# Flipping the attention output from PSUM into SBUF instead of in place, with its division and second flip moved later on VectorE

## The chip, the cores and the metric

The kernel runs on one core of a Trainium2 chip. Its time is the device time of one execution in microseconds (us), as the median of several runs. One more execution was recorded by the profiler, and all rows below come from that one.

## What is computed

Two layers of cross-attention follow one another. Each has 16 batch elements, 128 queries and 128 context rows of width 256, 32 query heads on 8 key/value heads, head width 8. All data are float32.

```python
q = x @ Wq + bq                  # 128 x 256, 32 heads of 8
k = ctx @ Wk + bk                # 128 x 64, 8 heads of 8
v = ctx @ Wv + bv
scores = einsum(q, k) / sqrt(8) + mask        # 4 query heads share one k head
attn = softmax(scores)
out = einsum(attn, v) @ Wo + bo
x = layernorm(out + x) * gamma + beta         # input of the next layer
```

## The kernel before

The work is cut into 32 units u, one for each layer and batch element: u = 0 to 15 are layer 0, u = 16 to 31 are layer 1. Every engine has its own program, written out by hand as a loop over phases t, and in phase t it works on several units at once. The order inside a phase is the order of the calls in the code. Engines wait for each other on semaphores alone.

TensorE (PE) runs `phase(t)`: eight slots, kv = 0 to 7, each with `scores` of unit t (four matmuls into one of three banks `s_bank`, query rows down, for the row maximum) and `scoresT` of a key/value head that lies LAG = 15 slots back (one matmul into `t_bank`, transposed and with the maximum already subtracted through three extra rows of `q_stack`). Between the slots stand the rest of the unit's matmuls: `probs_v` (probabilities times v, in two halves of eight matmuls, each on 32 columns of the array), `transpose_max`, `project` (q, k and v of unit t+3), `project_out` (the output projection of unit t-3) and in the phases where layer 0 hands over to layer 1 `transpose_y`.

VectorE (DVE) takes the maximum of every `s_bank` (`maximum(t, kv)`, L433 before, L434 after). Between those it runs small steps: `flip_o` transposes the attention output in 32x32 blocks, `reciprocal` inverts the sums of the softmax, which lie in column 8 of every 16, `normalise` multiplies, `flip_attn` transposes 32x32 blocks again into `attnT`, the weights of `project_out`. `max_rows` splits the transposed maximum of unit t-1 into three bf16 parts (`max_parts`), which a DMA on SyncE's queue carries into `q_stack` (`load_max_rows`); `scoresT` of that unit's head 0, in slot 7, waits for it. `residual` adds `x_bo` and takes the statistics, `variance` ends them in the next phase.

ScalarE (ACT) takes the exponentials (`exp`, L346), GpSimd (POOL) does the layer norm of unit t-4 (`rstd`, `normed`, `scaled`, then `y` or `x_sb`), then `x_bo` (L324) and the bf16 split of q and k (L186, L187, L189), one after the other. All of its operands lie in SBUF.

The bank limit that ties TensorE to VectorE: `scores` number n waits until the maximum number n - 3 is done. The semaphore `flip_step` counts four steps of a unit on VectorE: flip_o 1, reciprocal 2, normalise 3, flip_attn 4.

Of the kernel before, what the change touches and what calls it, by code (L numbers as in the profile page):

```python
# [6 lines left out]
F32 = mybir.dt.float32  # L7
# [6 lines left out]
P = 128  # L14
LAYERS, BATCH, L, S, D = 2, 16, 128, 128, 256
HEADS, KV, HD = 32, 8, 8
# [18 lines left out]
MAXT_STEPS, FLIP_STEPS, NORM_STEPS, LN_STEPS = 3, 4, 4, 4  # L35
STACK_DMAS = 2
LEAD = KT * D
VW = 4 * HD


def live(u):
    return 0 <= u < UNITS
# [15 lines left out]
def need(engine, sem, count):  # L58

    if count > 0:  # L60
        engine.wait_ge(sem, count)


def cross_attention(nc, x, inputs, mask, lead, w_q1, w_kv, w_o, rows, out):
    with ExitStack() as ctx:
        def sb(name, shape, dt):
            return ctx.enter_context(nc.sbuf_tensor(name, shape, dt))
# [33 lines left out]
        v_ones = sb("v_ones", [P, RING, KV * VW + 2 * HD], F32)  # L101
        v_later = sb("v_later", [P, BATCH, KV * VW + 2 * HD], F32)
        probs = sb("probs", [P, 2, KV, GROUP * L], F32)
        recip = sb("recip", [P, HEADS], F32)
        attn = sb("attn", [P, D], F32)
        attnT = sb("attnT", [P, KT, L], F32)
# [19 lines left out]
        oT_bank = bank("oT_bank")  # L126
# [49 lines left out]
        flip_step = sem("flip_step")  # L176
# [238 lines left out]
        def _(dve):  # L415
# [27 lines left out]
                dve.wait_ge(maxT_step, MAXT_STEPS * u + 2)  # L443
                nc.vector.tensor_tensor(low, rest_ps, mid, ALU.subtract).then_inc(maxT_step, 1)

            o = oT_bank[:].rearrange("p (n c) -> p n c", c=2 * HD)

            def flip_o(u):

                dve.wait_ge(oT_ready, 2 * (u + 1))  # L450
                nc.vector.transpose(oT_bank[:], oT_bank[:]).then_inc(flip_step, 1)  # L451

            def reciprocal(u):
                dve.wait_ge(flip_step, FLIP_STEPS * u + 1)
                nc.vector.reciprocal(recip[:], o[:, :, HD]).then_inc(flip_step, 1)  # L455

            def normalise(u):
                dve.wait_ge(flip_step, FLIP_STEPS * u + 2)
                nc.vector.tensor_tensor(attn[:].rearrange("p (n d) -> p n d", d=HD), o[:, :, 0:HD],  # L459
                                        recip[:].unsqueeze(2).broadcast_to([P, HEADS, HD]), ALU.mult).then_inc(flip_step, 1)  # L460

            def flip_attn(u):

                dve.wait_ge(flip_step, FLIP_STEPS * u + 3)
                need(dve, proj_ready, u)
                nc.vector.transpose(attnT[:].rearrange("p k (b l) -> p b k l", b=4),  # L466
                                    attn[:].rearrange("p (b k c) -> p b k c", b=4, k=KT)).then_inc(flip_step, 1)
# [32 lines left out]
            for t in range(-AHEAD, UNITS + 5):  # L500
                if t == -AHEAD:
                    split_qk(dve, 0)
                    flag()
                if t == -AHEAD + 1:
                    split_qk(dve, 1)
                maximum(t, 0)
                if live(t - 4):
                    variance(t - 4)
                maximum(t, 1)
                if live(t - 3):  # L510
                    flip_o(t - 3)
                maximum(t, 2)
                if live(t - 3):
                    reciprocal(t - 3)
                    normalise(t - 3)
                if live(t - 1):
                    max_rows(t - 1)
                maximum(t, 3)
                if live(t - 3):
                    flip_attn(t - 3)  # L520
                maximum(t, 4)
                maximum(t, 5)
                if 0 <= t + V_AHEAD < BATCH:
                    values(t + V_AHEAD)
                maximum(t, 6)
                maximum(t, 7)
                if live(t - 3):
                    residual(t - 3)

        @block.tensor  # L530
        def _(pe):
# [79 lines left out]
            def probs_v(u, half):  # L611
                layer, b = place(u)
                pe.wait_ge(exp_done, KV * u + HALF * (half + 1))
                if half == 0:
                    need(pe, flip_step, FLIP_STEPS * (u - 1) + 3)
                    pe.wait_ge(v_ready, 2 * min(u + 1, BATCH))
                for odd in range(2):
                    for j in range(HALF):
                        kv = half * HALF + j
                        first = kv * VW + 2 * HD * (1 - odd)  # L620
                        v = v_ones[:, b % RING, first:first + VW] if layer == 0 else v_later[:, b, first:first + VW]
                        to = oT_bank[32 * j:32 * (j + 1)].rearrange("p (b h a l) -> p h a b l", b=4, h=2, a=2)[:, half]
                        mm = nc.tensor.matmul(  # L623
                            to, v, probs[:, u % 2, kv].rearrange("p (a c b l) -> p c a b l", a=2, c=2, b=4)[:, odd],
                            start=(odd == 0), stop=(odd == 1), skip_group_check=True)
                mm.then_inc(oT_ready, 1)

# [22 lines left out]
            def phase(t, masked):  # L650
# [14 lines left out]
                scoresT(g + 3, masked)  # L665
                scores(t, 4, masked)
                scoresT(g + 4, masked)
                scores(t, 5, masked)
                scoresT(g + 5, masked)
                if live(t - 2):  # L670
                    probs_v(t - 2, 0)
                scores(t, 6, masked)
                scoresT(g + 6, masked)
                if live(t - 3):
# [61 lines left out]
```

## Time and profile before

| | |
|---|---|
| time, median of 3 runs | 346.41 us (342.94 to 348.95) |
| time of the profiled execution | 342.94 us |
| span of its trace | 341.2 us |
| TensorE busy | 290.9 us, 85% |
| VectorE busy | 283.0 us, 83% |
| GpSimd busy | 207.0 us, 61% |
| ScalarE busy | 194.0 us, 57% |
| granted TensorE clock, mean | 0.948 |

1.7 us of the execution lie outside of the span. Busy shares are averages over a start-up, 32 phases and an end; the rows below are from single phases, so that the order of waits can be seen. TensorE's mean clock is below 1 because of the start-up and the end; from 67 to 308 us it is 1.00. The time of one phase is the distance between two starts of the same instruction.

### The profile page before, as it was taken

The page shows a single profiled execution, that of the slowest core. Times are in us where ns is not written, and L with a number is a line of the kernel's source. Part 1 is how long each engine was busy: PE and PEld are TensorE (multiplying, and loading weights), DVE is VectorE, ACT ScalarE, POOL GpSimd, SP SyncE. Part 2 cuts the span into 40 slices and gives each one's busy share as a digit, 9 for nine tenths or more (in the row PEclk, how much of TensorE's full clock was granted, in tenths as well). Part 3 has the DMA queues.
Part 4 walks back from the last instruction along what each step waited for, and adds up shares of the span by engine and source line. Part 5 has one row for each costly group of instructions (what it writes and reads, how often), then busy time and mean ns, then how long its engine had stood idle before and what let it go on. Part 6 is the DMA issues. An engine that isn't in the chain of part 4 may idle for free.

```text
span 341.2 us, 8176 instructions
## 1 busy us (share of the span) xinstructions
PE 290.9 (85%) x2890; PEld 193.2 (57%) x2890; DVE 283.0 (83%) x657; ACT 194.0 (57%) x468; POOL 207.0 (61%) x303
## 2 busy tenths in 40 slices
PE   8267199599998999999899999999999999888760
PEld 4266176366666776766566666666666666554230
DVE  3427368499988999999999999999999999999651
ACT  3602167267666665676566666666666666555630
POOL 6303325358876777776666666666666666444655
PEclk9957679799999999999999999999999999999995
DMA  7584757624574465444534434444444444420000
GB/s 279 157 244 117 209 177 232 168 75 108 163 223 126 123 167 138 114 118 127 169 99 111 109 100 114 125 119 133 128 125 138 126 124 128 120 86 18 21 15 31
DMA packets 34555, 44.40 MB, mean 130 GB/s; under 512 B 11857, under 2 KB 28241, under 8 KB 31697
## 3 DMA queue, kind: packets, MB, share of 16 engines
q1 hardware_dynamic: 33952, 43.27, 44.7%
q8 instruction: 25, 0.41, 0.6%
q10 hardware_dynamic: 560, 0.59, 0.5%
q14 instruction: 18, 0.14, 0.1%
HBM read 33.10 MB, written 9.96 MB: 126 GB/s over the span
## 4 chain that ended last, share of the span: by engine, by line
DVE 35%; PE 32%; DMA 19%; issue 6%; ACT 4%; SPq 2%; POOL 2%; POOLq 0%; DVEq 0%; ACTq 0%
DVE row_max L433 19%; DMA q_stack<-max_parts 14%; PE oT_bank L623 8%; PE t_bank L562 7%; PE s_bank L542 5%; DMA q_scratch<-q_parts 4%; PE qkv_bank L588 4%; DVE oT_bank L451 4%; DVE attn L459 2%; ACT probs L346 2%; PE misc_bank L638 2%; PE qkv_bank L598 2%; DVE attnT L466 2%; DVE recip L455 2%; DVE max_parts L441 2%
## 5 line engine op out<-in xcount | busy, mean ns | idle before, releaser
L346 ACT ACTIVATE probs<-t_bank 128x512 f32<-128x512 f32 x256 | 149.5, 601 | 93.3 <-PE t_bank L562 92.8
L433 DVE TENSOR_REDUCE row_max<-s_bank 128x4 f32<-128x512 f32 x256 | 166.5, 674 | 29.2 <-PE s_bank L542 27.1
L562 PE MATMUL t_bank<-q_stack,k_stack 75*128 75x512 bf16 x256 | 99.0, 389 | 23.3 <-DMA q_stack<-max_parts 19.2
L542 PE MATMUL s_bank<-k_stack,q_stack 72*128 72x128 bf16 x1024 | 101.1, 223 | 11.5 <-DMA k_stack<-k_scratch 8.6
L542 PEld LDWEIGHTS s_bank<-k_stack,q_stack 72*128 72x128 bf16 x1024 | 74.8, 99 | 57.1 <-DVE row_max L433 16.6
L303 POOL TENSOR_TENSOR rstd<-var_eps,minus_half 128x1 f32<-128x1 f32 x32 | 18.0, 563 | 77.9 <-DVE var_eps L481 77.9
L562 PEld LDWEIGHTS t_bank<-q_stack,k_stack 75*128 75x128 bf16 x256 | 24.8, 98 | 37.3 <-DMA q_stack<-max_parts 17.2
L186 POOL TENSOR_TENSOR q_rest<-qT,q_parts 128x256 f32<-128x256 f32 x30 | 20.3, 675 | 40.2 <-ACT q_parts L355 40.2
L355 ACT ACTIVATE qT<-qkv_bank,bq_scaled 128x128 f32<-128x128 f32 x60 | 22.3, 372 | 33.6 <-PE qkv_bank L598 28.4
L305 POOL TENSOR_SCALAR normed<-z,mean_var,rstd 128x256 f32<-128x256 f32 x32 | 39.3, 1227 | 3.3
L638 PE MATMUL misc_bank<-wo_sb,attnT 128*128 128x256 f32 x128 | 34.7, 393 | 2.4 <-DVE attnT L466 2.4
L623 PE MATMUL oT_bank<-probs,v_ones 128*32 128x256 f32 x512 | 35.1, 393 | 0.0
L623 PE MATMUL oT_bank<-probs,v_later 128*32 128x256 f32 x512 | 34.3, 385 | 0.5 <-issue 0.5
L638 PEld LDWEIGHTS misc_bank<-wo_sb,attnT 128*128 128x128 f32 x128 | 22.8, 189 | 8.2 <-DVE attnT L466 6.1
L308 POOL TENSOR_TENSOR scaled<-normed,rows_sb 128x256 f32<-128x256 f32 x32 | 23.3, 727 | 2.7
L451 DVE STREAM_TRANSPOSE oT_bank<-oT_bank 128x512 f32<-128x512 f32 x32 | 23.1, 722 | 1.4 <-PE oT_bank L623 1.4
L324 POOL TENSOR_TENSOR x_bo<-x_sb,rows_sb 128x256 f32<-128x256 f32 x32 | 23.5, 735 | 0.0
L355 ACT ACTIVATE q_parts<-qkv_bank,bq_scaled 128x128 bf16<-128x128 f32 x60 | 22.4, 373 | 0.0
L623 PEld LDWEIGHTS oT_bank<-probs,v_later 128*32 128x32 f32 x512 | 13.6, 109 | 14.3 <-issue 7.2
L189 POOL TENSOR_TENSOR q_parts<-q_rest,q_parts 128x256 bf16<-128x256 f32 x30 | 20.1, 671 | 2.4
L623 PEld LDWEIGHTS oT_bank<-probs,v_ones 128*32 128x32 f32 x512 | 13.5, 110 | 13.9 <-issue 8.0
L187 POOL TENSOR_TENSOR q_parts<-qT,q_parts 128x256 bf16<-128x256 f32 x30 | 20.2, 672 | 0.0
(75 smaller groups left out, 339.4 us busy)
## 6 DMA issues: line engine op xcount, KB each, us to landing
q_stack<-q_scratch SPq DMA_DIRECT2D x32, 576.0 KB
q_scratch<-q_parts SPq DMA_DIRECT2D x32, 192.0 KB, 6.4
k_stack<-k_scratch SPq DMA_DIRECT2D x32, 144.0 KB
in_sb<-inputs SPq DMA_DIRECT2D x3, 1024.0 KB, 7.4
x_sb<-x SPq DMA_DIRECT2D x4, 512.0 KB, 6.2
result<-y SPq DMA_DIRECT2D x16, 128.0 KB, 2.1
k_scratch<-k_parts SPq DMA_DIRECT2D x48, 32.0 KB, 3.8
mask_sb<-mask SPq DMA_DIRECT2D x1, 1024.0 KB, 7.2
```

Source lines behind the costliest of these rows:

```text
L186: engine.tensor_tensor(rest, f, parts[0], ALU.subtract).then_inc(step, 1)
L305: nc.gpsimd.tensor_scalar(normed[:], z[:], mean_var[:, 0:1], rstd[:, 0:1], ALU.subtract, ALU.mult).then_inc(ln_step, 1)
L308: nc.gpsimd.tensor_tensor(scaled[:], normed[:], rows_sb[:, layer, D:2 * D], ALU.mult).then_inc(ln_step, 1)
L324: nc.gpsimd.tensor_tensor(x_bo[:], x_sb[:, b], rows_sb[:, layer, 0:D], ALU.add).then_inc(x_bo_ready, 1)
L346: nc.scalar.activation(probs[:, u % 2, kv], t_bank[kv % 2][:], ACT.Exp).then_inc(exp_done, 1)
L355: nc.scalar.activation(q, project_bank(u)[:, k * L:(k + 1) * L], ACT.Identity, bias=bq_scaled[:, layer * KT + k:layer * KT + k + 1], scale ...
L433: nc.vector.tensor_reduce(row_max[:, u % 2, GROUP * kv:GROUP * (kv + 1)], s_bank[(KV * u + kv) % S_BANKS][:].rearrange("p (g s) -> p g s", ...
L451: nc.vector.transpose(oT_bank[:], oT_bank[:]).then_inc(flip_step, 1)
L542: mm = nc.tensor.matmul(to[:, g * S:(g + 1) * S], q_stack[0:TERM_ROWS, slot, GROUP * kv + g], k_stack[0:TERM_ROWS, slot, kv], start=(g == ...
L562: mm = nc.tensor.matmul(t_bank[kv % 2][:], k_stack[0:STACK_ROWS, slot, kv], q_stack[0:STACK_ROWS, slot, GROUP * kv:GROUP * (kv + 1)], star ...
L623: mm = nc.tensor.matmul(to, v, probs[:, u % 2, kv].rearrange("p (a c b l) -> p c a b l", a=2, c=2, b=4)[:, odd], start=(odd == 0), stop=(o ...
L638: mm = nc.tensor.matmul(proj_ps, attnT[:, k], wo_sb[:, layer, k], start=(k == 0), stop=(k == KT - 1))
```

## The change

The attention output of a unit, which `probs_v` leaves in `oT_bank` (PSUM), is no longer transposed in place. `flip_o` now writes it to a new buffer `o_sb` in SBUF, and `reciprocal` and `normalise` read it there. The layout in `oT_bank` is changed so that each matmul of `probs_v` writes 256 columns in a row, and the sorting of the blocks is done by the pattern with which `flip_o` reads. `normalise` moves from right behind `reciprocal` to behind `maximum(t, 3)`, and `flip_attn` from behind `maximum(t, 3)` to behind `maximum(t, 4)`. On TensorE `probs_v(t - 2, 0)` moves from behind slot 5 to behind slot 4, and it waits for `flip_o` of the unit before (step 1) instead of for `normalise` (step 3). Nothing is added or removed in arithmetic.

```diff
--- before.py
+++ after.py
@@ -101,6 +101,7 @@
         v_ones = sb("v_ones", [P, RING, KV * VW + 2 * HD], F32)
         v_later = sb("v_later", [P, BATCH, KV * VW + 2 * HD], F32)
         probs = sb("probs", [P, 2, KV, GROUP * L], F32)
+        o_sb = sb("o_sb", [P, 16 * VW], F32)
         recip = sb("recip", [P, HEADS], F32)
         attn = sb("attn", [P, D], F32)
         attnT = sb("attnT", [P, KT, L], F32)
@@ -443,24 +444,28 @@
                 dve.wait_ge(maxT_step, MAXT_STEPS * u + 2)
                 nc.vector.tensor_tensor(low, rest_ps, mid, ALU.subtract).then_inc(maxT_step, 1)
 
-            o = oT_bank[:].rearrange("p (n c) -> p n c", c=2 * HD)
+            def blocks(v):
+
+                return v.rearrange("p (b n c) -> p b n c", b=4, n=4)
 
             def flip_o(u):
 
                 dve.wait_ge(oT_ready, 2 * (u + 1))
-                nc.vector.transpose(oT_bank[:], oT_bank[:]).then_inc(flip_step, 1)
+                nc.vector.transpose(blocks(o_sb[:]), oT_bank[:].rearrange("p (n b l) -> p b n l", n=4, b=4)
+                                    ).then_inc(flip_step, 1)
 
             def reciprocal(u):
                 dve.wait_ge(flip_step, FLIP_STEPS * u + 1)
+                o = o_sb[:].rearrange("p (n c) -> p n c", c=2 * HD)
                 nc.vector.reciprocal(recip[:], o[:, :, HD]).then_inc(flip_step, 1)
 
             def normalise(u):
                 dve.wait_ge(flip_step, FLIP_STEPS * u + 2)
+                o = o_sb[:].rearrange("p (n c) -> p n c", c=2 * HD)
                 nc.vector.tensor_tensor(attn[:].rearrange("p (n d) -> p n d", d=HD), o[:, :, 0:HD],
                                         recip[:].unsqueeze(2).broadcast_to([P, HEADS, HD]), ALU.mult).then_inc(flip_step, 1)
 
             def flip_attn(u):
-
                 dve.wait_ge(flip_step, FLIP_STEPS * u + 3)
                 need(dve, proj_ready, u)
                 nc.vector.transpose(attnT[:].rearrange("p k (b l) -> p b k l", b=4),
@@ -512,13 +517,14 @@
                 maximum(t, 2)
                 if live(t - 3):
                     reciprocal(t - 3)
-                    normalise(t - 3)
                 if live(t - 1):
                     max_rows(t - 1)
                 maximum(t, 3)
                 if live(t - 3):
+                    normalise(t - 3)
+                maximum(t, 4)
+                if live(t - 3):
                     flip_attn(t - 3)
-                maximum(t, 4)
                 maximum(t, 5)
                 if 0 <= t + V_AHEAD < BATCH:
                     values(t + V_AHEAD)
@@ -612,16 +618,16 @@
                 layer, b = place(u)
                 pe.wait_ge(exp_done, KV * u + HALF * (half + 1))
                 if half == 0:
-                    need(pe, flip_step, FLIP_STEPS * (u - 1) + 3)
+                    need(pe, flip_step, FLIP_STEPS * (u - 1) + 1)
                     pe.wait_ge(v_ready, 2 * min(u + 1, BATCH))
                 for odd in range(2):
                     for j in range(HALF):
                         kv = half * HALF + j
                         first = kv * VW + 2 * HD * (1 - odd)
                         v = v_ones[:, b % RING, first:first + VW] if layer == 0 else v_later[:, b, first:first + VW]
-                        to = oT_bank[32 * j:32 * (j + 1)].rearrange("p (b h a l) -> p h a b l", b=4, h=2, a=2)[:, half]
                         mm = nc.tensor.matmul(
-                            to, v, probs[:, u % 2, kv].rearrange("p (a c b l) -> p c a b l", a=2, c=2, b=4)[:, odd],
+                            oT_bank[32 * j:32 * (j + 1), half * 2 * L:(half + 1) * 2 * L].rearrange("p (a l) -> p a l", a=2), v,
+                            probs[:, u % 2, kv].rearrange("p (a c l) -> p c a l", a=2, c=2)[:, odd],
                             start=(odd == 0), stop=(odd == 1), skip_group_check=True)
                 mm.then_inc(oT_ready, 1)
 
@@ -665,10 +671,10 @@
                 scoresT(g + 3, masked)
                 scores(t, 4, masked)
                 scoresT(g + 4, masked)
+                if live(t - 2):
+                    probs_v(t - 2, 0)
                 scores(t, 5, masked)
                 scoresT(g + 5, masked)
-                if live(t - 2):
-                    probs_v(t - 2, 0)
                 scores(t, 6, masked)
                 scoresT(g + 6, masked)
                 if live(t - 3):
```

VectorE, from `flip_o` of a unit to the last maximum of the phase, in layer 1. The names at `row_max<-` are the three score banks. Before:

```order
L451 STREAM_TRANSPOSE oT_bank<-oT_bank 128x512
L433 TENSOR_REDUCE row_max<-s_bank1 128x4
L455 RECIPROCAL recip<-oT_bank 128x32
L459 TENSOR_TENSOR attn<-oT_bank,recip 128x256
L441 TENSOR_TENSOR max_parts<-misc_bank,max_parts 32x128
L442 TENSOR_TENSOR misc_bank<-misc_bank,max_parts 32x128
L444 TENSOR_TENSOR max_parts<-misc_bank,max_parts 32x128
L433 TENSOR_REDUCE row_max<-s_bank2 128x4
L466 STREAM_TRANSPOSE attnT<-attn 128x4x2x32
L433 TENSOR_REDUCE row_max<-s_bank0 128x4
```

And the same piece of VectorE's program after:

```order
L454 STREAM_TRANSPOSE o_sb<-oT_bank 128x512
L434 TENSOR_REDUCE row_max<-s_bank1 128x4
L460 RECIPROCAL recip<-o_sb 128x32
L442 TENSOR_TENSOR max_parts<-misc_bank,max_parts 32x128
L443 TENSOR_TENSOR misc_bank<-misc_bank,max_parts 32x128
L445 TENSOR_TENSOR max_parts<-misc_bank,max_parts 32x128
L434 TENSOR_REDUCE row_max<-s_bank2 128x4
L465 TENSOR_TENSOR attn<-o_sb,recip 128x256
L434 TENSOR_REDUCE row_max<-s_bank0 128x4
L471 STREAM_TRANSPOSE attnT<-attn 128x4x2x32
L434 TENSOR_REDUCE row_max<-s_bank1 128x4
```

The split of the maximum now stands one instruction earlier, `normalise` behind the maximum of slot 3, and the second flip one maximum later; three maxima of the phase are left behind it, where there were four.

TensorE, from `scoresT` of slot 4 to `scores` of the next phase's slot 0, in layer 1. L638 (L644 after) is `project_out`. Before:

```order
L562 MATMUL t_bank1<-q_stack,k_stack 128x512
L542 MATMUL s_bank1<-k_stack,q_stack 128x128 x4
L562 MATMUL t_bank0<-q_stack,k_stack 128x512
L623 MATMUL oT_bank<-probs,v_later 32x2x4x32 x8
L542 MATMUL s_bank2<-k_stack,q_stack 128x128 x4
L562 MATMUL t_bank1<-q_stack,k_stack 128x512
L638 MATMUL misc_bank<-wo_sb,attnT 128x256 x2
L542 MATMUL s_bank0<-k_stack,q_stack 128x128 x4
```

And after:

```order
L568 MATMUL t_bank1<-q_stack,k_stack 128x512
L628 MATMUL oT_bank<-probs,v_later 32x256 x8
L548 MATMUL s_bank1<-k_stack,q_stack 128x128 x4
L568 MATMUL t_bank0<-q_stack,k_stack 128x512
L548 MATMUL s_bank2<-k_stack,q_stack 128x128 x4
L568 MATMUL t_bank1<-q_stack,k_stack 128x512
L644 MATMUL misc_bank<-wo_sb,attnT 128x256 x2
L548 MATMUL s_bank0<-k_stack,q_stack 128x128 x4
```

The eight matmuls of `probs_v` stand one slot earlier; `project_out` keeps its place, ahead of slot 7.

## Rows read from the trace of the kernel before

**Rows 1.** By source line: `transpose_max` on TensorE, one start a phase, in three stretches.
```profile
L609 PE MATMUL misc_bank<-identf,row_max x11: 272/273/273, 67.3 to 160.4; 128*32 128x128 f32 x11
L609 PE MATMUL misc_bank<-identf,row_max x7: 272/272/273, 160.4 to 213.8; 128*32 128x128 f32 x7
L609 PE MATMUL misc_bank<-identf,row_max x12: 272/273/273, 213.8 to 308.1; 128*32 128x128 f32 x12
```

**Rows 2.** Timeline of VectorE, 241 to 250 us: start, duration, instruction.
```profile
241.34 0.34 DVE L455 RECIPROCAL recip<-oT_bank 128x32 f32<-128x32 f32 x1
241.71 0.42 DVE L459 TENSOR_TENSOR attn<-oT_bank,recip 128x256 f32<-128x256 f32 x1
242.17 0.28 DVE L441 TENSOR_TENSOR max_parts<-misc_bank,max_parts 32x128 bf16<-32x128 f32 x1
...
243.00 0.69 DVE L433 TENSOR_REDUCE row_max<-s_bank 128x4 f32<-128x512 f32 x1
243.72 0.45 DVE L466 STREAM_TRANSPOSE attnT<-attn 128x256 f32<-128x256 f32 x1
244.09 2.44 DVE L433 TENSOR_REDUCE row_max<-s_bank 128x4 f32<-128x512 f32 x4
246.46 0.41 DVE L473 TENSOR_TENSOR z<-misc_bank,x_bo 128x256 f32<-128x256 f32 x1
...
248.04 0.15 DVE L481 TENSOR_SCALAR var_eps<-mean_var 128x1 f32<-128x1 f32 x1
...
249.92 0.34 DVE L455 RECIPROCAL recip<-oT_bank 128x32 f32<-128x32 f32 x1
```

**Rows 3.** Timeline of TensorE in the same phase; in brackets the idle time and its releaser.
```profile
244.22 1.13 PE L638 MATMUL misc_bank<-wo_sb,attnT 128*128 128x256 f32 x4
245.19 0.39 PE L542 MATMUL s_bank<-k_stack,q_stack 72*128 72x128 bf16 x4
245.88 0.39 PE L562 MATMUL t_bank<-q_stack,k_stack 75*128 75x512 bf16 x1 [0.30 <-DMA q_stack<-max_parts]
```

**Rows 4.** Timeline of TensorE, 94 to 95 us: scores of slot 1.
```profile
94.69 0.40 PE L542 MATMUL s_bank<-k_stack,q_stack 72*128 72x128 bf16 x4
```

**Rows 5.** Timeline of VectorE, the maximum that waited for those scores.
```profile
95.12 0.69 DVE L433 TENSOR_REDUCE row_max<-s_bank 128x4 f32<-128x512 f32 x1 [0.58 <-PE s_bank L542]
```

**Rows 6.** Waits by engine, 67 to 161 us: total us, times, longest.
```profile
PE t_bank L562 <- DMA q_stack<-max_parts: 2.5, 3, 1.3
PEld t_bank L562 <- ACT probs L346: 2.7, 10, 0.3
```

**Rows 7.** Groups by line and form: count, busy us, mean ns of one, idle before.
```profile
L638 PE MATMUL misc_bank<-wo_sb,attnT 128*128 128x256 f32 x128 | 34.7, 393 | 2.4 <-DVE attnT L466 2.4
L623 PE MATMUL oT_bank<-probs,v_later 128*32 128x256 f32 x512 | 34.3, 385 | 0.5 <-issue 0.5
L451 DVE STREAM_TRANSPOSE oT_bank<-oT_bank 128x512 f32<-128x512 f32 x32 | 23.1, 722 | 1.4 <-PE oT_bank L623 1.4
L466 DVE STREAM_TRANSPOSE attnT<-attn 128x256 f32<-128x256 f32 x32 | 14.3, 446 | 1.0
L473 DVE TENSOR_TENSOR z<-misc_bank,x_bo 128x256 f32<-128x256 f32 x32 | 13.2, 411 | 6.7 <-PE misc_bank L638 4.2 <-POOL x_bo L324 2.5
L186 DVE TENSOR_TENSOR q_rest<-qT,q_parts 128x256 f32<-128x256 f32 x2 | 0.9, 426 | 3.9 <-ACT q_parts L355 3.9
```

**Rows 8.** Timeline of GpSimd, 239 to 246 us.
```profile
239.69 0.56 POOL L303 TENSOR_TENSOR rstd<-var_eps,minus_half 128x1 f32<-128x1 f32 x1 [2.31 <-DVE var_eps L481]
...
243.24 0.73 POOL L324 TENSOR_TENSOR x_bo<-x_sb,rows_sb 128x256 f32<-128x256 f32 x1
...
245.31 0.67 POOL L189 TENSOR_TENSOR q_parts<-q_rest,q_parts 128x256 bf16<-128x256 f32 x1
```

**Rows 9.** Timeline of GpSimd in layer 0.
```profile
142.76 0.56 POOL L303 TENSOR_TENSOR rstd<-var_eps,minus_half 128x1 f32<-128x1 f32 x1 [1.62 <-DVE var_eps L481]
...
146.22 0.73 POOL L324 TENSOR_TENSOR x_bo<-x_sb,rows_sb 128x256 f32<-128x256 f32 x1
```

## The prediction

> **What bounds the kernel now.** I read the starts of one instruction per phase first, to get the time of a phase in each stretch, then one phase of VectorE, TensorE and GpSimd side by side, then the waits. Three stretches come out [rows 1]. From 67.3 to 160.4 us (layer 0) ten phases take 93.1 us. From 160.4 to 213.8 six phases take 53.4, 8.9 each. From 213.8 to 308.1 eleven phases take 94.3, 8.57 each.
>
> In the last stretch VectorE has no idle time at all: from one reciprocal to the next, 241.34 to 249.92, its instructions follow each other without a hole [rows 2], 8.58 us. TensorE waits there, for the DMA of the maximum rows, by 0.30 us a phase [rows 3]. In layer 0 TensorE is the bound: a phase without a DMA wait takes 9.01 us, as the extra k and v projections and the transposes of y fill it; ten times in the stretch it stands 0.27 us for an exponential, in slot 5, and three times for the DMA, 2.5 us in all [rows 6]. Ten phases of 9.01 are 90.1, so the late DMAs cost that stretch 3.0.
>
> **The change on VectorE's own time.** An instruction that waits for nothing starts 0.07 to 0.09 us before the end of the one ahead; in five places of a phase there is a gap of 0.03 instead, among them reciprocal to normalise and normalise to the split of the maximum (241.71 - 241.34 = 0.37 for 0.34 of work; 242.17 - 241.71 = 0.46 for 0.42) [rows 2]. Today normalise takes 0.46. Behind the maximum of slot 3 it takes over the gap that flip_attn has there (243.72 - 243.00 = 0.72), and its follower can overlap: 0.42 - 0.08 = 0.34. flip_attn keeps its 0.37 (244.09 - 243.72). That is 0.12 less, 8.58 to 8.46.
>
> Bounds for what else may change. flip_o writes to SBUF rather than PSUM: the flip that stays in SBUF takes 446 ns for 256 elements and the PSUM one 722 for 512 [rows 7], which one line of 1.08 ns an element joins without a step between the two memories; I take 0, and 0.03 either way. reciprocal and normalise from SBUF: z, with one input in PSUM, takes 411 ns, the split of q, both in SBUF, 426 [rows 7]; so -0.015 to +0.015 for each, taken as nothing. The contiguous 256 columns of probs_v: a matmul with the output in pieces of 32 takes 385 ns, one with a contiguous output 393 [rows 7]; so nothing.
>
> **The maximum rows leave earlier.** max_rows starts 0.46 sooner behind reciprocal, so its DMA too. The 0.30 wait of TensorE in layer 1 goes. In layer 0 each of the three DMA-bound phases gets 0.46 shorter. SyncE's queue has the same order as before.
>
> **probs_v one slot earlier.** In layer 0 the eight matmuls now stand between slot 4 and slot 5, where TensorE stood 0.27 for the exponential that slot 5 needs [rows 6]: it comes during them. TensorE needs 9.01 - 0.27 = 8.74. The exponentials that probs_v itself needs are those scoresT of slot 4 already waited for. Its new wait, for flip_o alone, ends about two slots ahead. In layer 1 TensorE has spare time; nothing.
>
> **A new wait: the second flip comes too late for slot 7.** project_out follows flip_attn by 0.05 (244.17 to 244.22), scores of slot 7 start 0.97 behind it (245.19) [rows 2, 3], and a maximum can start 0.43 after its scores' start (94.69 to 95.12) [rows 4, 5]. From flip_attn's start that is 0.45 + 0.05 + 0.97 + 0.43 = 1.90 us until the maximum of slot 7 can run. VectorE gets there today after 0.37 + 3 x 0.59 = 2.14 (four maxima in 246.46 - 244.09 = 2.37, 0.59 each), so it is covered. With the flip one maximum later it gets there after 0.37 + 2 x 0.59 = 1.55: it stands 0.35 us, and behind it queue the maximum, z, the statistics and all of the next phase. The layer 1 phase becomes 8.46 + 0.35 = 8.81, longer than 8.57. In layer 0 two v copies (0.26) stand in between, so it stands 0.09 only: 8.46 + 0.26 + 0.09 = 8.81 again, over TensorE's 8.74.
>
> So without more, the stretches are: layer 0, ten of 8.81 and 3.0 - 3 x (0.46 - 0.20) = 2.2 for DMAs, 90.3 (-2.8); middle, six of 8.81, 52.9 (-0.5); last, eleven of 8.81, 96.9 (+2.6). Sum -0.7: the change cancels itself, 342.94 to 342.2.
>
> **normalise against GpSimd.** With o_sb, normalise reads two tensors from SBUF. The trace has such VectorE instructions only in the start-up (L186, two of 426 ns [rows 7]), when GpSimd runs nothing; in all 32 phases VectorE never has more than one SBUF tensor as input. Where will it stand? Its distance from var_eps is 1.88 (248.04 to 249.92) + 0.37 + 0.83 (242.17 to 243.00) + 0.72 = 3.80, so it starts 3.57 after GpSimd's rstd, which follows var_eps by 0.23 (var_eps of the unit ahead is 8.58 earlier, 239.46, rstd 239.69). That is 243.26 in layer 1, right where x_bo begins (243.24 to 243.97), and 146.33 in layer 0, inside x_bo (146.22 to 146.95) [rows 8, 9]. If the two engines do not disturb each other, it costs 0; if normalise has to wait until x_bo is through, 0.62 to 0.71. No row decides between these ends. I take the upper, 0.65: the only case of this form in the trace is one beside which GpSimd was idle, and GpSimd works on SBUF without a break exactly where the instruction is put. The choice is the largest of this prediction, and the lower end stays as a rival.
>
> The Trainium skill, SBUF — State Buffer, section "Who interferes with whom", speaks against the change: VectorE and GpSimd share one read port, an instruction of VectorE with two SBUF inputs needs it, and whoever comes second is blocked for the whole of the other's instruction. By it the wait is the rest of x_bo; without it, none. No row of before shows either, as none has the pair.
>
> The 0.65 lies ahead of flip_attn and so ahead of everything in the loop: 8.81 + 0.65 = 9.46 a phase. Layer 0: ten of 9.46, and one DMA phase that stays longer (the longest of the three waits is 1.3 [rows 6], so 9.01 + 1.3 - 0.46 = 9.85, 0.4 over): 95.0, +1.9. Middle: 56.8, +3.4. Last: 104.1, +9.8. Sum +15.1, and 342.94 + 15.1 = 358.0. The profiled execution is the lowest of the three runs, 3.5 under the median of 346.41; a median of after may lie as much higher, which goes into the range.
>
> **Rivals.**
> No wait of normalise: 342.2, as summed. For it: GpSimd's rows lie undisturbed beside all of VectorE's; against it: none of those had this form.
> Only in layer 0, as at 243.26 normalise may just come first: +1.9 - 0.5 + 2.6 = +4.0, 346.9. It decides at 0.02 us.
> Faster: normalise unhindered and the stall at slot 7 gone too, because scores of slot 7 or project_out come sooner than in rows 3. Then 8.46 in layer 1 and 8.74 in layer 0: 87.4 + 3.0 - 3 x (0.46 - 0.27) = 89.8 (-3.3), 50.8 (-2.6), 93.1 (-1.2), sum -7.1, 335.8. Against it: the 0.97 is a row, and it must shrink by a third.
> Much slower: GpSimd's instructions follow without a break and normalise gets no turn until the pause ahead of L189 (245.31) [rows 8], 2.05 us: phases of 10.86, 108.6 + 65.2 + 119.5 = 293.3 for 240.8, so 395. It needs that a waiting engine is passed over twice.
> The cancelled case would turn slow if the wait is above 0.28 a phase: 27 phases x 0.28 = 7.6, less the 0.7, is 2% of 343.
>
> **How the numbers follow.** The wait of 0.65 in both layers 0.45; no wait 0.30; layer 0 alone 0.12; faster 0.07; the long wait 0.06. The time is 358. The range leaves out the last two and reaches from the cancelled case (342.2, a little under) to the forecast with 0.71 a phase (358.0 + 27 x 0.06 = 359.6) and the median's distance and a bit (365): 341 to 365. Slower by over 2% (about what a measurement of this kernel can tell from no change) is 0.45 + 0.06 and a third of the layer 0 case, 0.55; within 2% is 0.30 and the rest of it, 0.38; faster 0.07.
>
> **What the new profile would show.** VectorE's normalise with a duration over 0.42 or idle time ahead of it, near the end of a GpSimd instruction, and phases of 9.4 to 9.5: the forecast. normalise at 0.42 and phases of 8.8: the first rival. An idle time of about 0.35 (layer 1) and 0.1 (layer 0) ahead of slot 7's maximum, released by TensorE's scores: the stall. No wait of slot 7's scoresT for the DMA in layer 1, and none of slot 5's for the exponential. The forecast is wrong if the wait is not there or has another length; the cancelling sum is wrong if the stall is absent.

## The result, and the profile after

| | before | after |
|---|---|---|
| time, median | 345.71 us (4 runs, 342.94 to 348.95) | 358.49 us (4 runs, 357.04 to 364.07) |
| ratio after / before | | 1.036, 95% interval 1.031 to 1.042 |
| time of the profiled execution | 342.94 us | 358.59 us |
| span | 341.2 us | 356.8 us |
| granted TensorE clock, mean | 0.948 | 0.936 |

The change makes the kernel 3.6% slower: 358.5 us, where 358.0 was forecast. Most executions of a kernel lie close together and a few take over 1.5% more; ratios leave these few out, so a ratio can differ a little from the quotient of two medians.

The starts of `transpose_max` (L615 now) in the trace of the changed kernel, by the same three stretches of 10, 6 and 11 phases as in [rows 1]:

```profile
L615 PE MATMUL misc_bank<-identf,row_max x11: 272/273/421, 67.9 to 162.3; 128*32 128x128 f32 x11
L615 PE MATMUL misc_bank<-identf,row_max x7: 272/272/273, 162.3 to 218.1; 128*32 128x128 f32 x7
L615 PE MATMUL misc_bank<-identf,row_max x12: 272/273/273, 218.1 to 323.8; 128*32 128x128 f32 x12
```

94.4 us for 93.1 before (+1.3), 55.8 for 53.4 (+2.4), 105.7 for 94.3 (+11.4). The sum is +15.1 of the 15.65 between the two profiled executions.

The groups by line and form: count, busy us, mean ns of one, idle before.

```profile
L465 DVE TENSOR_TENSOR attn<-o_sb,recip 128x256 f32<-128x256 f32 x32 | 26.0, 814 | 1.0
L454 DVE STREAM_TRANSPOSE o_sb<-oT_bank 128x512 f32<-128x512 f32 x32 | 22.6, 706 | 0.7 <-PE oT_bank L628 0.7
L644 PE MATMUL misc_bank<-wo_sb,attnT 128*128 128x256 f32 x128 | 36.9, 412 | 26.4 <-DVE attnT L471 26.3
L628 PE MATMUL oT_bank<-probs,v_later 128*32 128x256 f32 x512 | 35.5, 396 | 0.1
```

`normalise` (L465) takes 814 ns in the mean. `flip_o` has 706 ns for the 722 of [rows 7], `probs_v` 396 for 385. TensorE's idle time ahead of `project_out`, waiting for the second flip, has grown from 2.4 us to 26.4.

One `normalise` on VectorE, timeline at 184 to 187 us:

```profile
183.92 0.69 DVE L434 TENSOR_REDUCE row_max<-s_bank 128x4 f32<-128x512 f32 x1
184.64 0.92 DVE L465 TENSOR_TENSOR attn<-o_sb,recip 128x256 f32<-128x256 f32 x1
185.49 0.68 DVE L434 TENSOR_REDUCE row_max<-s_bank 128x4 f32<-128x512 f32 x1
186.09 0.43 DVE L471 STREAM_TRANSPOSE attnT<-attn 128x256 f32<-128x256 f32 x1
```

And GpSimd at the same time:

```profile
183.87 0.73 POOL L313 TENSOR_TENSOR x_sb<-scaled,rows_sb 128x256 f32<-128x256 f32 x1
184.56 0.73 POOL L325 TENSOR_TENSOR x_bo<-x_sb,rows_sb 128x256 f32<-128x256 f32 x1
185.24 0.85 POOL L187 TENSOR_TENSOR q_rest<-qT,q_parts 128x256 f32<-128x256 f32 x1
```

`normalise` begins 0.08 behind `x_bo` and ends at 185.56, 0.27 behind its end. The wait does not show as idle time: it lies inside the duration, 0.92 instead of 0.42.

### The profile page after: what moved, and what is told of

Its sections match the earlier page's. It is cut to its first block, busy times and chain, and to the rows that moved or that the text cites. A ratio compares the mean times of both kernels' runs of the same rounds, so it can differ in the third digit from the quotient of the medians.

```text
span 356.8 us, 8176 instructions
## 1 busy us (share of the span) xinstructions
PE 293.2 (82%) x2890; PEld 194.3 (54%) x2890; DVE 293.7 (82%) x657; ACT 193.4 (54%) x468; POOL 211.2 (59%) x303
## 4 chain that ended last, share of the span: by engine, by line
DVE 49%; PE 24%; DMA 11%; issue 10%; SPq 2%; POOL 2%; ACT 1%; POOLq 0%; DVEq 0%; ACTq 0%
DVE row_max L434 23%; PE misc_bank L644 7%; DVE attn L465 6%; DMA q_stack<-max_parts 6%; PE s_bank L548 5%; DVE o_sb L454 5%; PE oT_bank L628 5%; PE t_bank L568 4%; DMA q_scratch<-q_parts 4%; DVE z L478 3%; DVE attnT L471 3%; DVE max_parts L442 2%; DVE recip L460 2%; DVE misc_bank L443 2%; PE qkv_bank L594 1%
## 5 line engine op out<-in xcount | busy, mean ns | idle before, releaser
L434 DVE TENSOR_REDUCE row_max<-s_bank 128x4 f32<-128x512 f32 x256 | 170.4, 675 | 36.3 <-PE s_bank L548 35.2
L548 PE MATMUL s_bank<-k_stack,q_stack 72*128 72x128 bf16 x1024 | 102.9, 226 | 11.2 <-DMA k_stack<-k_scratch 9.0
L548 PEld LDWEIGHTS s_bank<-k_stack,q_stack 72*128 72x128 bf16 x1024 | 75.8, 101 | 58.4 <-issue 25.2
L644 PE MATMUL misc_bank<-wo_sb,attnT 128*128 128x256 f32 x128 | 36.9, 412 | 26.4 <-DVE attnT L471 26.3
L187 POOL TENSOR_TENSOR q_rest<-qT,q_parts 128x256 f32<-128x256 f32 x30 | 24.1, 805 | 40.4 <-ACT q_parts L356 40.4
L644 PEld LDWEIGHTS misc_bank<-wo_sb,attnT 128*128 128x128 f32 x128 | 22.2, 192 | 38.1 <-DVE attnT L471 35.9
L628 PE MATMUL oT_bank<-probs,v_later 128*32 128x256 f32 x512 | 35.5, 396 | 0.1
L465 DVE TENSOR_TENSOR attn<-o_sb,recip 128x256 f32<-128x256 f32 x32 | 26.0, 814 | 1.0
L454 DVE STREAM_TRANSPOSE o_sb<-oT_bank 128x512 f32<-128x512 f32 x32 | 22.6, 706 | 0.7 <-PE oT_bank L628 0.7
```

Source lines behind the costliest of these rows:

```text
L187: engine.tensor_tensor(rest, f, parts[0], ALU.subtract).then_inc(step, 1)
L434: nc.vector.tensor_reduce(row_max[:, u % 2, GROUP * kv:GROUP * (kv + 1)], s_bank[(KV * u + kv) % S_BANKS][:].rearrange("p (g s) -> p g s", ...
L454: nc.vector.transpose(blocks(o_sb[:]), oT_bank[:].rearrange("p (n b l) -> p b n l", n=4, b=4)).then_inc(flip_step, 1)
L548: mm = nc.tensor.matmul(to[:, g * S:(g + 1) * S], q_stack[0:TERM_ROWS, slot, GROUP * kv + g], k_stack[0:TERM_ROWS, slot, kv], start=(g == ...
L628: mm = nc.tensor.matmul(oT_bank[32 * j:32 * (j + 1), half * 2 * L:(half + 1) * 2 * L].rearrange("p (a l) -> p a l", a=2), v, probs[:, u % ...
L644: mm = nc.tensor.matmul(proj_ps, attnT[:, k], wo_sb[:, layer, k], start=(k == 0), stop=(k == KT - 1))
```

## Experiments

Each ratio is against the kernel before, measured on the same chip. No kernel leaves out any of the computation. The diffs show the lines that matter. The time of a phase is again the distance between starts of `transpose_max`.

**The buffer without the moves (e1).** From the changed kernel, the old order on VectorE and TensorE, and the old wait of `probs_v`.

```diff
                     reciprocal(t - 3)
+                    normalise(t - 3)
                 if live(t - 1):
                     max_rows(t - 1)
                 maximum(t, 3)
                 if live(t - 3):
-                    normalise(t - 3)
-                maximum(t, 4)
-                if live(t - 3):
                     flip_attn(t - 3)
+                maximum(t, 4)
```

> The new buffer and layout alone: flip_o writes o_sb, reciprocal and normalise read it, but VectorE and TensorE keep the order of the kernel before. If normalise waits for GpSimd's running instruction: it starts about 2.0 us after rstd, right as GpSimd's scaled begins (0.73 long), and should read 0.8 to 1.1 us instead of 0.42, in nearly every phase; the maximum rows leave as much later, phases of 9.1 to 9.3 in layer 1, about 355 to 360 us. If the slowdown of normalise in the changed kernel came from its place in the order, it reads 0.42 here and the kernel is at 342 to 346. If it came from reading o_sb in SBUF as such, with its strides, it is the same 0.9 to 1.0 whatever GpSimd does, in every phase including the last ones, where GpSimd pauses.

355.75 us, ratio 1.032 (1.029 to 1.035). `normalise` by source line (count, then ns min/median/max), then seven undisturbed phases of layer 1:

```profile
L465 DVE TENSOR_TENSOR attn<-o_sb,recip x32: 424/967/979, 55.4 to 343.4; 128x256 f32<-128x256 f32 x32
L614 PE MATMUL misc_bank<-identf,row_max x8: 272/272/273, 225.6 to 289.5; 128*32 128x128 f32 x8
```

A phase takes 63.9 / 7 = 9.13, which is 0.56 over the 8.57 of before, and `normalise` is 0.54 longer. Here it meets GpSimd's `scaled`, not `x_bo` (it starts at 246.08, `scaled` at 246.04), so the loss is not tied to one place in the order. The buffer alone carries nearly the whole loss.

**The moves without the buffer (e2).** The flip in place in PSUM as before, but `normalise` behind `max_rows` and `flip_attn` behind maximum 4; `probs_v` in its old slot.

```diff
                     reciprocal(t - 3)
-                    normalise(t - 3)
                 if live(t - 1):
                     max_rows(t - 1)
+                if live(t - 3):
+                    normalise(t - 3)
                 maximum(t, 3)
+                maximum(t, 4)
                 if live(t - 3):
                     flip_attn(t - 3)
-                maximum(t, 4)
```

> The order alone, nearly: the flip stays in place in PSUM, so normalise has one SBUF input; the split of the maximum stands ahead of normalise, and flip_attn behind the maximum of slot 4, as in the changed kernel. Theory: normalise 0.42 in all 32 phases, a stall of about 0.35 us of VectorE ahead of slot 7's maximum in layer 1, phases of 8.8, time within 1% of before (341 to 345 against 343). Rival, that the late second flip costs nothing: phases of 8.5 in layer 1 and 337 to 339. Rival, that the late flip with TensorE's idle time lowers its clock: granted clock under 1 somewhere in 200 to 320 us and phases above 9.

347.07 us, ratio 1.008 (1.004 to 1.013). `normalise` takes its 425 all 32 times, with GpSimd as busy as ever:

```profile
L459 DVE TENSOR_TENSOR attn<-oT_bank,recip x32: 424/425/426, 56.4 to 333.9; 128x256 f32<-128x256 f32 x32
L610 PE MATMUL misc_bank<-identf,row_max x9: 272/273/273, 221.9 to 291.5; 128*32 128x128 f32 x9
```

Eight phases in 69.6, 8.70 each: the moves together cost 0.13 a phase, the buffer's reads four times that. The stall ahead of slot 7's maximum is there (0.27 us in each of the 11 phases from 200 to 290 us), and the granted clock is 1.00 in that stretch.

**GpSimd silent beside `normalise`, layer 1 only (e3).** The changed kernel; from phase 20 on, `variance` (which starts GpSimd's layer norm) stands behind `normalise`, and `add_bo` of the unit ahead before the layer norm.

```diff
-                if live(t - 4):
+                if live(t - 4) and t < 20:
                     variance(t - 4)
...
                     normalise(t - 3)
+                if live(t - 4) and t >= 20:
+                    variance(t - 4)
```

> The changed kernel, but from phase 20 on variance stands behind normalise and GpSimd makes x_bo first, so that GpSimd has nothing to run while normalise does; same instructions, same operands. If GpSimd's running instruction is what normalise waits for: 0.42 to 0.43 from phase 20 on and still 0.8 to 1.0 ahead of it, phases of 8.8 there instead of 9.3 and 11.0, and the time 8 to 11 us under the changed kernel. If o_sb's strides are the cause: normalise stays at 0.9 to 1.0 and the time does not move by more than 2 us.

367.61 us, ratio 1.068 (1.063 to 1.073): slower, where a gain was expected. Yet `normalise` did what the theory says, and at once:

```profile
L467 DVE TENSOR_TENSOR attn<-o_sb,recip x17: 425/920/930, 70.6 to 220.1; 128x256 f32<-128x256 f32 x17
L467 DVE TENSOR_TENSOR attn<-o_sb,recip x13: 424/424/426, 228.9 to 348.7; 128x256 f32<-128x256 f32 x13
```

The time went elsewhere. `store_y`, which waits for the layer norm's `y` on SyncE's queue, held up what is behind it there (waits of SyncE's queue, 240 to 275 us):

```profile
SPq L257 <- POOL y L313: 17.1, 4, 4.3
```

The 576 KB load of `q_stack` then left 3.3 us ahead of the maximum rows' 24 KB (timeline of SyncE's queue):

```profile
244.80 0.36 SPq L257 DMA_DIRECT2D result<-y  x1
245.28 0.81 SPq L240 DMA_DIRECT2D q_stack<-q_scratch  x1
...
248.58 0.78 SPq L253 DMA_DIRECT2D q_stack<-max_parts  x1
```

and TensorE waited for the rows (its timeline, idle time in brackets):

```profile
254.40 0.39 PE L572 MATMUL t_bank<-q_stack,k_stack 75*128 75x512 bf16 x1 [2.08 <-DMA q_stack<-max_parts]
```

Stretches at the lower granted clock came on top (six between 234 and 340 us). The run settles the duration of `normalise` but not what it is worth, hence the next.

**The same, with `store_y` behind `store_parts` (e7).**

```diff
+                if BATCH <= t - 4 < UNITS and t >= 20:
+                    store_y(t - 4)
```

> The kernel with GpSimd idle during normalise from phase 20 on, with the store of y moved behind the store of the q parts on SyncE's queue, as there the queue stood for y and pushed the stack load in front of the maximum rows. If that queue made every second phase 12 to 13 us: now all phases from 20 on near 8.8, normalise at 0.42 to 0.43 there, and 348 to 352 us, 7 to 10 under the changed kernel. If the half clock made them: they stay at 12 to 13.

349.16 us, ratio 1.017 (1.010 to 1.024). Phases take 9.31 up to phase 19 and then (source line of `transpose_max`)

```profile
L621 PE MATMUL misc_bank<-identf,row_max x8: 272/273/273, 224.4 to 286.1; 128*32 128x128 f32 x8
```

61.7 / 7 = 8.81 (single phases read 8.82 and 8.83). None of VectorE's or TensorE's own work was taken away; it is only that GpSimd pauses while `normalise` runs. The 0.50 is the wait for GpSimd: `normalise` takes 0.42 from phase 20 on, and 0.92 in most phases ahead of it. The changed kernel was run once more beside this one (e8):

> The changed kernel once more, on the same chip as the others of this group: 1.03 to 1.045 of before, normalise at 0.9 to 1.0 in most phases, phases of 9.3 with a few of 11. The number of half-clock stretches may differ from the first trace, as nothing in the program fixes them; each should cost 1 to 2 us.

357.70 us, ratio 1.043 (1.037 to 1.050), so the mended kernel is 8.5 us under it, having changed layer 1 alone. The ten phases at 8.8 in its trace are 5 us of that. The rest was not traced to a cause; the two also differ in the granted clock, which falls to the lower level three times from 229 us on in e8 and twice, from 309 us on, in e7.

**One operand in PSUM instead (e9).** The changed kernel with `recip` in free columns of a PSUM bank, and `reciprocal` behind `max_rows`.

```diff
-        recip = sb("recip", [P, HEADS], F32)
+        recip = misc_bank[:, D:D + HEADS]
```

> The changed kernel with recip in a free part of the misc bank in PSUM, and therefore reciprocal behind the split of the maximum instead of ahead of it. normalise stands where it stood, GpSimd works as before, o_sb is read as before; only one of its two inputs has left SBUF. If it is two SBUF inputs that make it wait for GpSimd: normalise 0.42 to 0.43 in all 32 phases, phases of 8.8 in both layers, a ratio to before of 0.99 to 1.01. If any read of SBUF beside GpSimd waits, or o_sb's strides cost: 0.9 to 1.0 as in the changed kernel and a ratio of 1.03 to 1.045.

344.60 us, ratio 1.000 (0.997 to 1.002). `normalise` now has one SBUF input, like before, and GpSimd is untouched:

```profile
L465 DVE TENSOR_TENSOR attn<-o_sb,misc_bank x32: 410/411/422, 57.7 to 332.8; 128x256 f32<-128x256 f32 x32
L615 PE MATMUL misc_bank<-identf,row_max x8: 272/273/273, 221.9 to 283.7; 128*32 128x128 f32 x8
```

8.83 a phase: the wait is gone, and with it the half-clock stretches from 200 to 300 us (below); the rest is as it was. This is the cancelled case of the prediction, and its result (no change) too. What remains over the 8.57 is the stall at slot 7, still there (timeline of VectorE, the maximum of slot 7):

```profile
255.18 0.69 DVE L434 TENSOR_REDUCE row_max<-s_bank 128x4 f32<-128x512 f32 x1 [0.28 <-PE s_bank L548]
```

**The stall taken away as well (e10).** `max_rows`, `reciprocal`, `normalise`, maximum 3, `flip_attn`, maximum 4: the second flip as early as before, the split of the maximum early too.

```diff
                     reciprocal(t - 3)
-                maximum(t, 3)
-                if live(t - 3):
                     normalise(t - 3)
-                maximum(t, 4)
+                maximum(t, 3)
                 if live(t - 3):
                     flip_attn(t - 3)
+                maximum(t, 4)
```

> The one before with normalise right behind reciprocal and flip_attn back behind the maximum of slot 3. Theory: neither the wait for GpSimd nor the stall at slot 7 is left, and unlike with the flip in place TensorE's probs_v does not wait for normalise. VectorE's phase in layer 1 is 8.35 without a stall, TensorE's in layer 0 is 8.75: ratio to before 0.97 to 0.98. Rival: another loop takes over, as with the flip in place: phases of 8.55 or more in layer 1 and a ratio of 0.99 to 1.0; or the clock falls where TensorE idles.

335.48 us, ratio 0.976 (0.972 to 0.980): faster than both kernels. VectorE's timeline in one phase of layer 1:

```profile
252.82 0.28 DVE L442 TENSOR_TENSOR max_parts<-misc_bank,max_parts 32x128 bf16<-32x128 f32 x1
...
254.06 0.42 DVE L465 TENSOR_TENSOR attn<-o_sb,misc_bank 128x256 f32<-128x256 f32 x1
254.39 0.68 DVE L434 TENSOR_REDUCE row_max<-s_bank 128x4 f32<-128x512 f32 x1
254.99 0.43 DVE L471 STREAM_TRANSPOSE attnT<-attn 128x256 f32<-128x256 f32 x1
255.35 2.45 DVE L434 TENSOR_REDUCE row_max<-s_bank 128x4 f32<-128x512 f32 x4
```

and GpSimd's:

```profile
253.93 0.72 POOL L313 TENSOR_TENSOR y<-scaled,rows_sb 128x256 f32<-128x256 f32 x1
```

`normalise` (254.06 to 254.48) lies wholly inside `y` and takes 0.42. Four maxima follow the flip without a hole. Phases take 8.46 in layer 1, where 8.35 had been expected, although VectorE waits for nobody from 200 to 290 us; those of layer 0 without a late DMA take 8.74, as forecast for TensorE alone.

The same order with `recip` back in SBUF (e11):

```diff
-        recip = misc_bank[:, D:D + HEADS]
+        recip = sb("recip", [P, HEADS], F32)
```

> The same as the one before, with recip back in SBUF and nothing else different. normalise then starts about 2.85 us after rstd, where GpSimd's y or x_sb begins, and should take 0.9 to 1.0 us instead of 0.42 in most phases, the phases 0.45 to 0.55 longer than there, so 10 to 15 us in time. If they come out alike, two SBUF inputs are not what it waits for.

345.77 us, ratio 1.004 (1.001 to 1.007). One operand's place is worth 10.3 us by the medians: `normalise` takes 820 in the median, and seven phases 62.3, 8.90 each.

```profile
L465 DVE TENSOR_TENSOR attn<-o_sb,recip x32: 424/820/882, 56.9 to 333.6; 128x256 f32<-128x256 f32 x32
L614 PE MATMUL misc_bank<-identf,row_max x8: 272/273/273, 221.7 to 284.0; 128*32 128x128 f32 x8
```

**Is `o_sb` needed for that (e5, e6)?** The flip in place, in the same order but for `reciprocal`, which stays ahead of `max_rows`; against the kernel before:

```diff
                     reciprocal(t - 3)
-                    normalise(t - 3)
                 if live(t - 1):
                     max_rows(t - 1)
+                if live(t - 3):
+                    normalise(t - 3)
                 maximum(t, 3)
```

> The same as the kernel with the flip in place and the late second flip, with one line moved: flip_attn back behind the maximum of slot 3. Theory, the stall at slot 7 comes from the late second flip: no idle time of VectorE ahead of slot 7's maximum in layer 1, phases there of 8.35 (8.70 less the 0.35), against 8.58 in the kernel before; layer 0 as before but for the shorter DMA waits; 336 to 339 us on the scale of 343 for before, ratio about 0.98. Rival, that the stall is TensorE's slot order itself and not the flip: phases stay at 8.7 and the time at 1.01.

346.37 us, ratio 0.998 (0.992 to 1.003), phases of 8.55 instead of the 8.35 expected. TensorE's timeline shows what was overlooked:

```profile
251.27 1.07 PE L624 MATMUL oT_bank<-probs,v_later 128*32 128x256 f32 x16 [0.59 <-ACT probs L346]
```

The releaser named is ScalarE, but `normalise` ended at 251.16 (it started at 250.74 and took 0.42), and `probs_v` must wait until it has read the bank. With `probs_v` behind slot 4 as well:

```diff
                 scoresT(g + 4, masked)
+                if live(t - 2):
+                    probs_v(t - 2, 0)
                 scores(t, 5, masked)
                 scoresT(g + 5, masked)
-                if live(t - 2):
-                    probs_v(t - 2, 0)
```

> The one before with probs_v half 0 behind slot 4 of TensorE instead of slot 5, its wait unchanged. Theory: in layer 0 the wait for the exponential (0.27 a phase) is filled, phases there go from 9.01 to 8.75 to 8.9 and the kernel gains 1 to 2 us more, ratio about 0.975. Rival: probs_v now waits for normalise of the unit before, which lies in the same bank, and TensorE stands as long as it gained; no change, or 1 to 2 us lost.

354.42 us, ratio 1.030 (1.024 to 1.036), phases of 8.99. TensorE stands 1.29 ahead of `probs_v`, to within 0.11 of `normalise`'s end (255.59 + 0.42):

```profile
256.12 1.07 PE L624 MATMUL oT_bank<-probs,v_later 128*32 128x256 f32 x16 [1.29 <-ACT probs L346]
```

In this order `o_sb` has a worth of its own: the bank is free after the first flip, two steps earlier.

**TensorE's clock (e4).** In the changed kernel some phases take 11.0 and the one behind each 8.6 to 8.8. The changed kernel by windows (columns: us, busy us and count of PE, PEld, DVE, ACT, POOL, then granted clock, DMA share, GB/s):

```profile
242.30:245.70 3.40, 3.16 (x14) 2.24 (x14) 2.12 (x5) 0.33 (x1) 1.06 (x2) 0.56 0.65 188
262.80:266.20 3.40, 3.40 (x26) 1.89 (x28) 2.76 (x7) 1.19 (x2) 0.43 (x1) 0.56 0.76 206
227.00:323.00 96.00, 83.08 (x832) 51.13 (x830) 87.53 (x190) 54.07 (x122) 56.29 (x74) 0.95 0.38 107
```

The granted clock is 0.56 over 3.4 us, twice: for nearly all of it the lower level, 1.2 GHz. In each phase TensorE stands about 1.2 us ahead of `project_out` (14.8 us in the 12 phases from 200 to 320 us). In its timeline the half-clock stretch begins behind such a pause:

```profile
262.33 1.26 PE L644 MATMUL misc_bank<-wo_sb,attnT 128*128 128x256 f32 x4 [1.37 <-DVE attnT L471]
...
265.23 1.73 PE L628 MATMUL oT_bank<-probs,v_later 128*32 128x256 f32 x16
```

A pair of phases then takes 11.02 + 8.77 = 19.79 for 2 x 9.32. The test fills TensorE's pause with repeated work of the same values, four times the scores of slot 6:

```diff
-                for g in range(GROUP):
+                for g in (*range(GROUP),) * (4 if kv == 6 else 1):
```

> The changed kernel with the scores of slot 6 run four times over into the same bank (the same values each time), 12 more matmuls and about 0.66 us of TensorE in each phase, where it stands about 1.4 us for flip_attn. In the changed kernel three or four phases have their matmuls at twice the length, with the granted clock at half, and take 11.0 us. If idle time in front of project_out is what lowers the clock: no phase of 11.0 in 200 to 320 us, all near 9.3, and 2 to 5 us less in time, though work was added. If the clock falls for another reason, or the idle left is still enough: phases of 11.0 remain and the time is the same or up to 2 us more.

360.37 us, ratio 1.049 (1.044 to 1.055). The same window:

```profile
227.00:323.00 96.00, 88.02 (x985) 56.98 (x983) 91.05 (x195) 55.19 (x124) 56.19 (x74) 1.00 0.39 112
```

No phase of 11.0 is left: with the pauses cut to 0.7 us and filled with work, the clock stays at the upper level. That the time would fall was wrong: undisturbed phases got 0.06 to 0.08 longer by the added work, some 2 us over the run, which takes back most of what three stretches cost. The profiled execution took 357.74 us for 358.59, but the ratio, 1.049, is above the 1.036 and 1.043 of the changed kernel.

That the pauses alone bring the half-clock stretches is not shown, and the traces speak against it. In the changed kernel itself the pause is as long in three phases (1.36, 1.37 and 1.35 us, from 282 to 301 us) behind which the clock stays at 1.00:

```profile
291.47 1.13 PE L644 MATMUL misc_bank<-wo_sb,attnT 128*128 128x256 f32 x4 [1.37 <-DVE attnT L471]
```

And e6, with a pause of 1.29 in every phase and TensorE busy for less of the time (77.73 us of 90, for 79.27 in the changed kernel), has none from 200 to 290 us:

```profile
200.00:290.00 90.00, 77.73 (x861) 53.24 (x861) 83.54 (x191) 55.78 (x134) 58.80 (x81) 1.00 0.43 120
```

Nearly all the other traces (not before, e4 and e10) also have one to three such stretches in their last phases, from 293 us on. A total can hold a few us of them; the phases that are compared here, from 200 to 290 us, hold none but in the changed kernel (e8 is the same program) and e3.

## Why the prediction was right, and where it was not

The likeliest case came in by its mechanism and its time. One size was too large, one too small and one term was missing, and together they cancelled.

**normalise's own 0.34.** Confirmed. In the kernel that waits for nothing (e10) maximum 3 follows `normalise` by 254.39 - 254.06 = 0.33.

**flip_o, reciprocal, contiguous columns at nothing.** Confirmed within the bounds given: 706 ns for 722. `probs_v` had 396 for 385 over the whole run, but half-clock stretches are in that mean; from 200 to 240 us, at a clock of 1.00, it has 385.

**The maximum rows earlier.** Confirmed in layer 1: waits by engine of the changed kernel, 200 to 320 us, show no DMA of `max_parts`, and ahead of `scoresT` only this of the exponential:

```profile
PEld t_bank L568 <- ACT probs L347: 0.4, 2, 0.2
```

In layer 0 it was mis-sized. One DMA phase was to stay 0.4 over the others; ten phases took 94.4 where ten of 9.32 make 93.2, so 1.2 over. The step that failed is that the longest of the three waits, 1.3, gets 0.46 shorter. It got longer (waits, 67 to 162 us):

```profile
PE t_bank L568 <- DMA q_stack<-max_parts: 1.7, 1, 1.7
```

That phase takes 11.02, at full clock, and the next one 8.77. The rows were issued at 98.85 us and TensorE started on them at 104.39, 5.54 later; in the kernel before it was 98.65 and 103.19, 4.54. The load of `inputs` ahead of them in the queue stood 2.71 us away instead of 3.57. That this is why they took longer is likely, not shown. The other two waits are gone.

**The stall at slot 7.** Confirmed. The maximum of slot 7 in the changed kernel, timeline of VectorE:

```profile
178.66 0.69 DVE L434 TENSOR_REDUCE row_max<-s_bank 128x4 f32<-128x512 f32 x1 [0.28 <-PE s_bank L548]
```

0.28 idle and the lost overlap of 0.07 are the 0.35. The phase without the other wait was forecast at 8.81 and is 8.83 (e9) and 8.81 (e7), 8.83 in layer 0 too.

**The wait for GpSimd.** The mechanism is confirmed by four comparisons: the moves without the buffer (425) against the buffer without the moves (967), GpSimd silent or not within one kernel (424 against 922), `recip` in PSUM or SBUF in two different orders (411 against about 920, 422 against 820). The place was right too: `normalise` starts at 184.64, 3.79 behind `var_eps` at 180.85, for 3.80 worked out. The size failed: the step that took the wait to last "until x_bo is through", 0.65. It ends 0.27 behind `x_bo`, less than its own 0.42, so the added time is 0.50 and a clean phase 9.32, not 9.46. The Trainium skill, SBUF — State Buffer, "Who interferes with whom", says that a VectorE instruction with two SBUF inputs contends with a GpSimd instruction that reads SBUF, over a port that one of them holds alone. The traces agree in which pairs collide: 0.38 to 0.58 us are added where the two begin within 0.2 us of each other, 0.23 where GpSimd's had begun 0.38 earlier (251.29 us). They do not show that nothing of `normalise` runs before GpSimd's instruction is through: it ends 0.27 to 0.29 behind it, for a duration of 0.42 alone. Which part is not held up, the traces do not say; beside `normed` it is hardly held up at all (last section).

**What the sum left out.** The granted clock. [rows 1] had none of this, and TensorE hardly paused before; a wait of 0.85 a phase (0.35 + 0.50) ahead of what feeds it should have raised the question. Three stretches cost 1.15 + 1.1 + 0.9 (pairs of 19.79, 19.75 and 19.52 for 18.64), 3.1 us.

The account against the forecast's +15.1: 27 phases x (0.50 - 0.65) = -4.1; the clock +3.1; the late DMA +0.8; 27 x 0.01 for the 8.82 in place of 8.81 +0.3. Together +0.1. That the time was met to 0.5 us is thus partly luck; without the clock it would have been some 3 us too high. The base was luck too: the +15.1 was added to 342.94, the lowest run of before. By the medians the change costs 12.8 us (345.71 to 358.49), and by the phases of one trace 15.1.

**The rivals.** The cancelled case was the right account of everything but the wait; e9 is it. The faster case (no stall, no wait) was priced at 335.8, and e10, which takes away both, measured 335.5 by its median and 334.8 profiled, though layer 1 has 8.46 by the flip being earlier, not by `project_out` coming sooner. "Only in layer 0" fell: in layer 1 `normalise` was delayed as well. The long wait fell too; none lasted beyond one GpSimd instruction (1004 ns at most, 0.58 over its own time).

What stays open: what brings the half-clock stretches, and why they fall on the phases they do. They lie at 242, 263 and 311 us in one run and at 229, 249 and 297 in the other of the same kernel.

## What to carry to other kernels

Before a VectorE operand moves from PSUM to SBUF, count the SBUF inputs of each VectorE instruction that reads it and look what GpSimd does at that moment: with two inputs the wait appears as a longer duration, not as idle time, and one operand kept in PSUM removes it. Moving a step later for one follower (the maximum rows) must be checked against the longest chain behind it, here flip, projection, scores, maximum. Where a change makes TensorE pause in every phase, ask for the granted clock as well; whether it falls, the pause alone does not tell.

## What the runs showed that was not expected

GpSimd pays too when it comes second: its `q_rest` takes 836 ns (mean of 8, 227 to 310 us) in the changed kernel, 668 in e9 where `normalise` has a PSUM operand.

```profile
L187 POOL TENSOR_TENSOR q_rest<-qT,q_parts 128x256 f32<-128x256 f32 x8 | 6.7, 836 | 0.0
```

The wait for GpSimd is not always the rest of its instruction. In the last phase of the changed kernel `normalise` starts 0.30 behind `normed`, which lasts 1.23, and yet takes 0.53, 0.11 over its own time (timelines of VectorE and GpSimd):

```profile
346.14 0.53 DVE L465 TENSOR_TENSOR attn<-o_sb,recip 128x256 f32<-128x256 f32 x1
345.84 1.23 POOL L306 TENSOR_SCALAR normed<-z,mean_var,rstd 128x256 f32<-128x256 f32 x1
```

It is the same in e1, e8 and e11 (0.52 each), and 0.42 in e10 with `recip` in PSUM. So what it costs depends on GpSimd's instruction and how far on it is; a step of VectorE with two SBUF inputs might be laid beside `normed` at little cost. No run tried that.

TensorE's clock fell to the lower level for 3.4 us at a time, three times in 100 us, in a kernel in which TensorE was busy for 83.08 of 96 us, and never between 67 and 325 us in the fastest one (e10):

```profile
67.00:325.00 258.00, 238.13 (x2539) 157.21 (x2538) 241.99 (x574) 167.73 (x399) 176.99 (x254) 1.00 0.42 119
```

A 24 KB transfer issued 3.3 us behind one of 576 KB on the same queue, with two others between (248.58 after 245.28 in e3), had TensorE wait until 254.40, 5.8 us after its issue.
